# Curvature flow and residual convolutions: H added by a transfer, its last sum on VectorE, rounding and clip of K on GpSimd, rows of 68 elements, a quarter of the descriptor scratch

**Trace summary.** How to read it: one execution, slowest core, us unless ns; L and a number is a source line. 1 busy time by engine, 2 the same in 40 slices (tenths; PEclk the granted TensorE clock), 3 DMA queues, 4 the chain that set the end, 5 groups by cost and what they waited for, 6 DMA issues and landing times. The chain is left out here.

```text
span 36501.2 us, 454331 instructions
## 1 busy us (share of the span) xinstructions
PE 33772.8 (93%) x126400; PEld 23151.7 (63%) x126400; DVE 31990.7 (88%) x30550; ACT 32936.7 (90%) x33722; POOL 21179.6 (58%) x10245
## 2 busy tenths in 40 slices
PE   5999999999999999999999999999999999989999
PEld 3666666666666666666666666666666666656666
DVE  8999999999999999999999999999999999991111
ACT  5999999999999999999999999999999999993333
POOL 3666666666666666666666666666666666660000
PEclk9999999999999999999999999999999999999999
DMA  6555555555555555555555555555555555553333
GB/s 220 129 130 129 129 124 124 130 129 129 130 130 129 130 129 124 122 130 130 130 130 129 129 129 129 126 120 129 130 129 129 129 130 130 130 113 87 87 87 87
DMA packets 3056143, 4603.99 MB, mean 126 GB/s; under 512 B 2307140, under 2 KB 2307268, under 8 KB 2733380
## 3 DMA queue, kind: packets, MB, share of 16 engines
q1 hardware_dynamic: 2686276, 3247.70, 35.8%
q0 software_dynamic: 368640, 1342.34, 19.5%
HBM read 582.33 MB, written 268.44 MB: 23 GB/s over the span
## 5 line engine op out<-in xcount | busy, mean ns | idle before, releaser
L646 PE MATMUL tame_slot<-tame_split,tame_M 128*128 128x512 f32 x51200 | 15682.4, 428 | 1820.1 <-DVE tame_ux L523 1315.9
L646 PE MATMUL tame_slot<-tame_halo,tame_M 128*128 128x512 f32 x51200 | 14235.0, 400 | 0.0
L646 PEld LDWEIGHTS tame_slot<-tame_split,tame_M 128*128 128x128 f32 x51200 | 9272.1, 189 | 6519.2 <-issue 2368.9
L646 PEld LDWEIGHTS tame_slot<-tame_halo,tame_M 128*128 128x128 f32 x51200 | 9692.9, 189 | 2494.2
L373 POOL DMA_DIRECT2D tame_U<-tame_slope x2560 | 2242.4, 876 | 10744.4 <-DVE tame_slope L577 10414.3
L367 POOL TENSOR_TENSOR tame_ux<-tame_ux,tame_cross 128x1024 f32<-128x1024 f32 x2560 | 7232.3, 2825 | 434.0 <-POOL tame_ux L361 432.6
L361 POOL TENSOR_TENSOR tame_ux<-tame_ux,tame_uy 128x1024 f32<-128x1024 f32 x2560 | 6815.6, 2662 | 45.7 <-DVE tame_uy L523 45.7
L355 POOL TENSOR_TENSOR tame_split<-tame_U,tame_split 128x1024 fp32r<-128x1024 f32 x2560 | 6415.1, 2506 | 21.6 <-ACT tame_split L397 21.6
L656 PE MATMUL tame_slot<-tame_uxy,tame_unit 128*128 128x512 f32 x10240 | 5024.8, 613 | 777.5 <-ACT tame_uxy L426 710.0
L435 ACT ACTIVATE tame_slope<-tame_slope 128x2048 f32<-128x2048 f32 x2560 | 4909.9, 1918 | 235.0
L656 PEld LDWEIGHTS tame_slot<-tame_uxy,tame_unit 128*128 128x128 f32 x10240 | 1748.5, 190 | 3064.7 <-DVE tame_slot L546 1823.9
(11 more groups left out here) (75 smaller groups left out, 41392.2 us busy)
## 6 DMA issues: line engine op xcount, KB each, us to landing
tame_halo<-tame_split SPq DMA_DIRECT2D x2560, 520.0 KB
tame_U<-tame_slope POOLq DMA_DIRECT2D x2560, 512.0 KB, 5.5
tame_halo<-tame_split SPq DMA_DIRECT2D x2560, 260.0 KB
tame_halo<-tame_split SPq DMA_DIRECT2D x5120, 65.0 KB
tame_U<-in_x SPq DMA_DIRECT2D x256, 512.0 KB, 4.6
tame_stage<-in_x SPq DMA_DIRECT2D x128, 1024.0 KB, 7.2
mixed<-tame_stage SPq DMA_DIRECT2D x128, 1024.0 KB, 6.9
out<-res SPq DMA_DIRECT2D x672, 192.0 KB
```

The lines of the kernel that those rows point to most:

```text
L646: last = nc.tensor.matmul(ps[name][:, b * BANK:(b + 1) * BANK], M[0:lanes, matrix, :], rows(c, part)[:, b * y:(b + 1) * y, :], start=(n < ...
```

**Starting point.**

| what | value |
| --- | --- |
| time, median of 3 (lowest, highest) | 36531.35 us (36519.8, 36532.21) |
| profiled execution: span | 36501.2 us |
| busy in the whole span: PE, DVE, ACT, POOL | 93%, 88%, 90%, 58% |
| DMA engines, all queues: q1 (issued by SP), q0 (issued by POOL) | 35.8%, 19.5% |
| DVE, mean of one: tensor addition or product (L546, L571) | 1.223 us, 1.214 us |
| POOL, mean of one: first sum of H (L361), second (L367), remainder (L355) | 2.662 us, 2.825 us, 2.506 us |
| executions of each such operation | 2560 |

**Task.**

```python
def step(u, _):
    ux, uy, uxx, uxy, uyy = _derivs(u)     # Sobel products, each clipped to +-10
    g2 = ux * ux + uy * uy
    denK = jnp.maximum(1.0 + g2, EPS)
    K = jnp.clip((uxx * uyy - uxy * uxy) / (denK * denK + EPS), -5.0, 5.0)
    denH = jnp.sqrt(1.0 + g2 + EPS)
    H = ((1.0 + uy * uy) * uxx - 2.0 * ux * uy * uxy + (1.0 + ux * ux) * uyy) / (2.0 * denH ** 3 + EPS)
    H = jnp.clip(H, -5.0, 5.0)
    diff = jnp.clip(alpha * K + beta * H, -1.0, 1.0)
    u = u + DT * diff
    u = jnp.pad(u[:, :, 1:-1, 1:-1], ((0, 0), (0, 0), (1, 1), (1, 1)), mode='edge')
    return (u, None)
u, _ = jax.lax.scan(step, x, None, length=10)
x = 0.7 * u + 0.3 * x
out = conv(relu(conv(x, w1) + b1), w2) + b2 + x
```

**Patch.**

- The rounding of U into the split (`high`) goes from ScalarE to GpSimd, the clip of K from VectorE to GpSimd.
- The last sum of H goes from GpSimd to VectorE, which writes it into the PSUM slot that held 1/denominator; that inverse now stays in place in SBUF.
- H is scaled by beta and the time step when it is multiplied, clipped into a tile of its own (`hout`), and added to U by a second accumulating transfer from GpSimd, which waits for that of K. VectorE's update is gone in the tame build.
- The edge copies come one period later, and the order of work within a period changes on each engine.
- Rows of the split and of the halo are 68 elements apart, not 65, and begin on 16 bytes.
- The scratch for transfer descriptors is 4096 bytes a partition (16384 by default).

The core of the diff:

```diff
-WIDE = PX + 1
+WIDE = PX + 4
-BEFORE = 1 + WIDE
+BEFORE = 4 + WIDE
...
+        hout = pair("hout")
...
-        inverse = slot[3]
+        num_h = slot[3]
...
             def edge_columns(t, c):
                 u = half_rows(c)
-                sp.wait_ge(updated, done(t, c))
+                if tame:
+                    sp.wait_ge(h_added[c % 2], added(t, c))
+                else:
+                    sp.wait_ge(updated, done(t, c))
...
@@ SyncE @@
             def period(t, k, kind, r):
                 filling = k % 2 == 0 and kind != "tail" and not (kind == "last" and k == CHUNKS - 2)
                 image, j = (k + 2) % CHUNKS // 2, (k + 2) % 4 // 2
+                c = k - 3
+                if exists(kind, c):
+                    edge_columns(t, c)
+                c = k - 4
+                ending = exists(kind, c) and ends(kind, c)
...
                 if filling:
                     sp.wait_ge(lo_ready, split_done(t, k - 5))
...
                     exchange(image, j, 0)
                 c = k - 3
...
-                c = k - 2
                 if exists(kind, c):
-                    edge_columns(t, c)
+                    edge_rows(t, c)
                 if filling:
                     exchange(image, j, 1)
-                if exists(kind, c):
-                    edge_rows(t, c)
...
@@ GpSimd @@
+            def high(t, c):
+                nc.gpsimd.tensor_copy(split_rows(c, 0), half_rows(c)).then_inc(hi_ready, 2)
...
-            def numerator_h(t, c):
-                pool.wait_ge(cross_term, done(t, c))
-                pool.wait_ge(sum_h, done(t, c))
-                nc.gpsimd.tensor_tensor(ux2[c % 2][:, :], ux2[c % 2][:, :], cross[c % 2][:, :],
-                                        ALU.add).then_inc(num_h_ready, 2)
+            def clip_k(t, c):
+                K = slope[c % 2][:, 1, :]
+                pool.wait_ge(k_ready, done(t, c))
+                nc.gpsimd.tensor_scalar(K, K, a_top, a_low, ALU.min, ALU.max).then_inc(k_clipped, 2)
...
+            def add_h(t, c):
+                pool.wait_ge(k_added[c % 2], added(t, c))
+                pool.wait_ge(h_clipped, done(t, c))
+                pool.sem_inc(h_taken, 1)
+                pool.dma_start(half(c), hout[c % 2][:, :], accum_op=ALU.add).then_inc(h_added[c % 2], 16)
...
             def period(t, k, kind, r):
-                if exists(kind, k - 5) and goes_on(kind, k - 5):
-                    low(t, k - 5)
+                splitting = exists(kind, k - 4) and goes_on(kind, k - 4)
                 if exists(kind, k - 1):
                     second_terms(t, k - 1)
-                    numerator_h(t, k - 1)
+                if exists(kind, k - 2) and tame:
+                    add_h(t, k - 2)
+                if splitting:
+                    next_high(t, k - 4, kind, r)
+                if exists(kind, k - 1):
+                    clip_k(t, k - 1)
                     if tame:
                         add_k(t, k - 1)
+                if splitting:
+                    low(t, k - 4)
...
@@ ScalarE @@
             def period(t, k, kind, r):
...
                 if exists(kind, k - 1):
                     square_uxy(t, k - 1, kind == "first" and k == 1)
-                    power(t, k - 1)
                     inverse_k(t, k - 1)
                 if exists(kind, k):
                     copy_ux(t, k, fresh)
                     square_ux(t, k, fresh)
+                if exists(kind, k - 1):
+                    power(t, k - 1)
+                    log_power(t, k - 1)
...
-                if exists(kind, k - 4) and goes_on(kind, k - 4):
-                    next_high(t, k - 4, kind, r)
                 if exists(kind, k - 1):
-                    log_power(t, k - 1)
+                    inverse_h(t, k - 1)
                 if exists(kind, k):
                     square_uy(t, k, fresh)
-                if exists(kind, k - 1):
-                    inverse_h(t, k - 1, kind == "first" and k == 1)
-                if exists(kind, k):
                     copy_uyy(t, k, first)
-                    square_slope(t, k)
+                    square_slope(t, k, fresh)
                     logs(t, k)
...
@@ VectorE @@
+            def numerator_h(t, c):
+                dve.wait_ge(sum_h, done(t, c))
+                dve.wait_ge(cross_term, done(t, c))
+                nc.vector.tensor_tensor(num_h[:, :], ux2[c % 2][:, :], num_h[:, :], ALU.add).then_inc(num_h_ready, 2)
...
-                nc.vector.tensor_tensor(slope[c % 2][:, 0, :], ux2[c % 2][:, :], inverse[:, :], ALU.mult).then_inc(
-                    h_ready, 2)
+                if tame and not fresh:
+                    dve.wait_ge(h_added[c % 2], added(t, c - 2))
+                stt(hout[c % 2][:, :], num_h[:, :], b_dt, slope[c % 2][:, 0, :], ALU.mult, ALU.mult).then_inc(h_ready, 2)
...
-                if tame:
-                    dve.wait_ge(k_added[c % 2], t * 4 + 16 * (c // 2 + 1))
-                    stt(half(c), Hh, b_dt, half(c), ALU.mult, ALU.add).then_inc(updated, 2)
-                    return
...
             def period(t, k, kind, r):
                 if exists(kind, k - 1):
                     term_uxx(t, k - 1)
+                if exists(kind, k - 2):
+                    clip_h(t, k - 2)
+                if exists(kind, k - 1):
                     determinant(t, k - 1)
                     term_uxy(t, k - 1)
-                if exists(kind, k - 2):
-                    curvature_h(t, k - 2)
-                    clip_h(t, k - 2)
+                if exists(kind, k - 2) and not tame:
+                    update(t, k - 2)
                 if exists(kind, k - 1):
+                    numerator_h(t, k - 1)
                     curvature_k(t, k - 1)
...
-                if exists(kind, k - 2):
-                    update(t, k - 2)
+                if exists(kind, k - 1):
+                    curvature_h(t, k - 1, kind == "first" and k < 3)
                 if exists(kind, k):
-                    sum_squares(t, k, kind == "first" and k < 2)
-                if exists(kind, k - 1):
-                    clip_k(t, k - 1)
-                if exists(kind, k):
+                    sum_squares(t, k)
...
-    nc = bacc.Bacc("TRN2", target_bir_lowering=False, num_devices=1)
+    nc = bacc.Bacc("TRN2", target_bir_lowering=False, num_devices=1,
+                   dynamic_dma_scratch_size=4096)
```

More of the change, by code:

```diff
@@ L154, in curvature_flow @@
         uxy2 = sb("uxy2", [P, HALF])
-        par = sb("par", [P, 6])
-        a_raw, b_raw, a_dt, b_dt, a_top, a_low = (par[:, i:i + 1] for i in range(6))
+        hout = pair("hout")
+        par = sb("par", [P, 8])
+        a_raw, b_raw, a_dt, b_dt, a_top, a_low, b_top, b_low = (par[:, i:i + 1] for i in range(8))
         slot = [ctx.enter_context(nc.psum_tensor(f"{path}slot{i}", [P, HALF], F32)) for i in range(4)]
         ps = {"ux": slot[0], "uy": slot[1], "uyy": slot[0], "uxy": slot[1], "uxx": slot[2]}
-        inverse = slot[3]
+        num_h = slot[3]
         params_in = sem("params_in")
@@ L168, in curvature_flow @@
         param_step = sem("param_step")
+        params_ready = sem("params_ready")
         x_in = [sem(f"x_in{k}") for k in range(CHUNKS)]
@@ L201, in curvature_flow @@
         k_added = [sem(f"k_added{j}") for j in range(2)]
+        h_added = [sem(f"h_added{j}") for j in range(2)]
         diff_sum = sem("diff_sum")
@@ L208, in curvature_flow @@
         blended = sem("blended")
-        k_taken, stage_done, stage_free, split_whole = sem("k_taken"), sem("stage_done"), sem("stage_free"), sem("split_whole")
+        k_taken, h_taken = sem("k_taken"), sem("h_taken")
+        stage_done, stage_free, split_whole = sem("stage_done"), sem("stage_free"), sem("split_whole")
         def half(c):
@@ L232, in split_done, with added @@
             return t + 2 * (c + 1) + BODY
+        def added(t, c):
+            return t * 4 + 16 * (c // 2 + 1)
         def exists(kind, c):
@@ L309, in period @@
                 image, j = (k + 2) % CHUNKS // 2, (k + 2) % 4 // 2
+                c = k - 3
[3 more added lines that the diff above has]
+                ending = exists(kind, c) and ends(kind, c)
+                if ending:
+                    sp.wait_ge(blended, r * CHUNKS + (c % CHUNKS + 1))
+                    sp.sem_inc(stage_done, 1)
+                    if goes_on(kind, c):
+                        load_half(r + 1, c % CHUNKS)
                 if filling:
@@ L316, in period @@
                 c = k - 3
[L317 to L322, removed]
-                c = k - 2
                 if exists(kind, c):
-                    edge_columns(t, c)
+                    edge_rows(t, c)
                 if filling:
                     exchange(image, j, 1)
-                if exists(kind, c):
-                    edge_rows(t, c)
-                c = k - 3
+                c = k - 4
                 if ending and c % 2:
@@ L356, in low, with next_high @@
                                         ALU.subtract).then_inc(lo_ready, 2)
```

(94 more changed lines are left out.)

**Predicted.** ScalarE and VectorE, both full, were taken to bound each half-image period; shrinking it from 12.39 to 11.6 to 11.7 us saves 0.73 us x 2560 = 1,870 us, giving 34,660 us, range 33,900 to 36,100.

**After the run.** Run time went up by 14.4%.

The changed kernel takes 41,787.99 us (median of 4; 41,768.82 to 41,798.57) against 36,531.78 us before: 5,256 us more, a ratio of 1.1438 with a 95% interval of 1.1424 to 1.1452. The forecast was 34,660 us, range 33,900 to 36,100.

The account below looks back on a forecast made before the run.

Parts of the forecast that it names:

- the sum for VectorE: VectorE's work per period: loses update (1.28 us) and clip of K (0.81), gains H's last sum (1.2) and 0.2: about 11.5 us.
- 12 us at most for GpSimd's: GpSimd's work per period: loses a 2.9 us sum, gains rounding, clip and a 0.9 us transfer issue; fits without its 3.9 us waiting.
- full engines taken as the only limit: Per half image, ScalarE and VectorE were taken as full and sharing the path, so a gain needs both to shrink.
- the period, 11.6 to 11.7 us: Time per half image, 12.39 us before, was to fall to 11.6 to 11.7 us, saving 0.73 us in each of 2560.
- 11.6 us for ScalarE: ScalarE's work per period: loses the rounding, about 0.95 us, and gives back 0.15 us for a wait: about 11.6 us.
- The way to a slower kernel that was named: GpSimd's loop: add landing after 8 us, rounding and clip 2.3 us each, two issues: 13.1 us, kernel 38,300 us; slower 0.11.

**Why the prediction was wrong.**

**The main cause.** The kernel became 5,256 us slower mainly because GpSimd's subtraction of the remainder came to run over VectorE's sum of squares and stopped it. That operation took 2.71 us in the mean for 1.23 us before, 2560 times. Of these, 2,431 began while the subtraction ran, and each ended 1.08 to 1.10 us after it, whether the two had overlapped by 0.8 or by 2.5 us; the other 129 took 1.22 us. With the subtraction cut to a sixteenth, and everything else of the change in place, the operation took 1.24 us and the kernel 38,037 us: 3,751 us of the 5,256, and 1.47 us less in each of 2560 periods come to about as much (3,770 us). The same stop could be made in the kernel before, with nothing else of the change, by putting the clip of K ahead of the update of U and the sum of squares: 3.38 us in the mean for the sum of squares, and 46,107 us for the kernel, in which a second stop, that of the clip of H, has a part.

**What stops what.** The sum of squares reads both inputs from SBUF. VectorE operations with one operand in PSUM kept their 1.2 to 1.3 us: with the subtraction moved behind the first sum of H, some 5,000 of them began while it ran, and none took more than 1.29 us. The Trainium skill has this in the page "SBUF — State Buffer", section "Who interferes with whom": "A DVE instruction with two SBUF inputs contends with a GpSimd instruction that reads SBUF". By the section "Summary: rules for kernel authors" of that page of the Trainium skill, the second one to issue blocks until the first finishes. The trace of the changed kernel agrees: where the two were together for 1.68 us, the sum of squares was 1.55 us longer and ended 1.10 us after the subtraction.

**The step that failed: the sum for VectorE.** The forecast was 11.5 us for VectorE's list, from operations as long as before, and 12 us at most for GpSimd's, each engine counted by itself. (Taken from the period of 12.39 us, the terms named for VectorE give 11.7 us and not 11.5; that changes nothing here.) The sum of squares stood in it at its old 1.23 us and measured 2.71 us. GpSimd's operations did cost what was forecast: rounding 1.33 us and clip 1.20 us, where 1.3 us was said. But in the kernel before, the subtraction followed the clip of K, and the sum of squares stood ahead of that clip, at a time when GpSimd idled for 3.9 us; the update of U, which also reads two inputs in SBUF, fell into the same time. I counted this idle time as free room. It was what kept the sum of squares clear. In the new order the sum of squares comes after K's product and the product for H, the subtraction comes after the clip of K and its transfer issue on GpSimd, and both fall into the same 2.7 us.

**A second step that failed: full engines taken as the only limit.** The forecast took the period, 11.6 to 11.7 us, from the longer of two lists, 11.6 us for ScalarE and 11.5 us for VectorE; that needs both to run without gaps. The change put the product for H, which needs ScalarE's inverse, directly ahead of the sum of squares, for which ScalarE's next operation waits. This makes a ring: 10.0 us of ScalarE, 0.3 us to hand over, 1.2 us for the product for H, and 1.3 us from the start of the sum of squares until ScalarE goes on. With the subtraction cut down, the period was still 12.77 us in the trace, more than the 12.4 us of before; no gain was left even without the stop. That the ring sets it is read from the trace and not shown by a run: the one order without it, with the product for H behind the sum of squares, met the subtraction again (3.28 us for the sum of squares, 44,172 us).

**What else was lost.** H now reaches U by a transfer that has to land first, the edges are copied one period later, and the blend in the last step of each image waits for them: 641 us in all for 51 us. From start to start of the sum of squares, over five rounds of 80 periods (four images each), the 12 periods around the blend took 190 us for 159 us before, and the other 68 took 14.50 us each for 12.54 us. Times 32 rounds that is 31 x 32 = 990 us and 1.96 x 68 x 32 = 4,260 us, together the measured loss. This parts the loss by place and not by cause, as the stop falls into the 12 periods too. With the subtraction cut down, the 12 took 185 us and the others 12.88 us: 830 and 740 us are left. How much of the 830 us is the wait for the edges was not tried without the stop; with the stop in place, the transfer of H cut to 1/16 brought that wait down to 83 us and the kernel down by 415 us.

**The way to a slower kernel that was named** was not the one that came. It was a loop of 13.1 us: an add that lands after 8 us, two operations of 2.3 us on GpSimd and two issues of 0.9 us. (As they stand, these terms add up to 14.4 us.) An add landed after 7.0 to 7.2 us over the whole run, the two operations took 1.33 and 1.20 us, and the add of H waited only 31 us in all for that of K. No wait of a transfer issue for descriptors shows: an issue took 0.88 us, as before. Cutting the second transfer to 1/16 left the sum of squares at 2.74 us. That chain is near, though: where the subtraction was put behind the first sum of H, the sum of squares was at 1.38 us, but the add of H waited 6,224 us for that of K, and the kernel took 40,521 us. Neither the alignment of the rows nor the smaller scratch was tried alone; a matmul started 0.93 us after the fourth before it (median), for 0.96 us before, so nothing of the loss is seen there.

**What to carry to other kernels.**

Before work goes to GpSimd, list the VectorE operations that work in SBUF alone, those with two inputs and clips in place, and look in the timeline at what GpSimd does during each: idle time of GpSimd may be what keeps them fast. Look at all of GpSimd's operations: with the subtraction moved out of the way, the clip of K, itself moved to GpSimd by the change, lengthened the 903 sums of squares that began under it to 1.59 us. An operation that kept its shape and doubled its duration was a stopped one here; compare its end with the end of the other engine's operation. And besides the sum of each engine, follow one result around: if engine A waits for B's last operation and that one for A's, the handovers add to a period that no engine's sum shows.

**What was not expected of the hardware.**

A one-input operation can be stopped too. The clip of H, in place in SBUF with two constants, took 0.70 us (median) in the kernel before, where it mostly started 0.1 us ahead of GpSimd's second sum. With the clip of K put ahead of the update and the sum of squares in that kernel, the clip of H began under the second sum, some 1.1 us into it, and took 1.82 us in the mean. The section "Who interferes with whom" of the page "SBUF — State Buffer" of the Trainium skill counts `tensor_scalar` among the operations that can contend with GpSimd, and this trace agrees. The period of that kernel became 3.9 us longer (16.28 us for 12.40); the two stops, 2.2 us and 1.1 us a period, make up 3.3 us of it, and where the rest comes from is not shown.
